# Field products of an edge sort laid tile by tile, with the source-block one-hot made a second time

### What does this kernel compute?

```python
edge_index = jnp.stack([src, dst])
x = _layernorm(x + _L0_gnn_ref(x, edge_index, ...))          # two sums over neighbours
x = _layernorm(x + _L1_gnn_ref(x, edge_weight, src, dst, ...))  # two weighted means over neighbours
x = _layernorm(x + _L2_gnn_ref(x, src, dst, ...))            # sums weighted by degree
x = _layernorm(x + _L3_gnn_ref(x, edge_index, ...))          # an MLP on every edge, mean over edges
```

```python
edge_feat = jnp.concatenate([x[i], x[j] - x[i]], axis=-1)
h = jax.nn.relu(edge_feat @ W1 + b1)
messages = jax.nn.relu(h @ W2 + b2)
out = jax.ops.segment_sum(messages, j, num_segments=N_NODES)
```

### Which lines change?

`fields` changes its order to tile, field, bucket: the 100 columns of a tile are one run. `marks` is in the order bucket, tile, so the products are no longer made from it. Instead DVE makes the source-block one-hot once more in the new order (from the ramp of bucket numbers and the tile's source blocks), straight into the first field's place, multiplies it by the target row into the second field's place and then by the source row in place: three instructions where two stood, each waiting for the one before on a new semaphore, `hot_fields`. For these, the three numbers of each edge have to stand as pairs of equal halfwords: ACT makes `rec_pairs` for each block (`pair_records`), with a new semaphore `pairs_made` on which the fields wait. `rec_pairs` lies in the tail of `tab`, and `grid_b` and `grid_t` move up by 100 halfwords.

```diff
         fields = halfwords(SORT_AT + 4 * MARKS_B + R_B, 2 * TPB * BUCKETS)\
-            .rearrange("p (f n k) -> p f n k", k=TPB, f=2)
+            .rearrange("p (k f n) -> p k f n", k=TPB, f=2)
...
+        rec_pairs = tail[:, 200:200 + 12 * TPB].rearrange("p (a k t two) -> p a k t two", a=2, k=3, two=2)
...
+            def pair_records(i):
+
+                if i >= 2:
+                    act.wait_ge(ranked, i - 1)
+                nc.scalar.copy(rec_pairs[:, i % 2, :, :, :],
+                               recs[:, :, i * TPB:(i + 1) * TPB].unsqueeze(3).to_broadcast([P, 3, TPB, 2]))\
+                    .then_inc(pairs_made, 1)
...
                 for g in range(QUADS):
                     n = (p - MEAN1) * QUADS + g
...
+                    if 2 * n + 1 < BLOCKS:
+                        pair_records(2 * n + 1)
                     if 0 <= 2 * n - 1 < BLOCKS:
                         keep_slots(2 * n - 1)
...
                     if 2 * n < BLOCKS:
                         keep_slots(2 * n)
+                    if 2 * n + 2 < BLOCKS:
+                        pair_records(2 * n + 2)
                     act.wait_ge(w_used, PIECES * (n + 1))
...
                 if i >= 1:
                     dve.wait_ge(placed, i)
-                for f in range(2):
-                    v.tensor_tensor(along(fields[:, f, :, :]), along(h), by_tile(i, 1 + f), ALU.mult)
+                dve.wait_ge(pairs_made, i + 1)
+                of = [along(fields[:, :, f, :]) for f in range(2)]
+                pair = [each(rec_pairs[:, i % 2, k], BUCKETS) for k in range(3)]
+                v.tensor_tensor(of[0], ramp(iota_c[:, :], TPB), pair[0], ALU.is_equal).then_inc(hot_fields, 1)
+                dve.wait_ge(hot_fields, 2 * i + 1)
+                v.tensor_tensor(of[1], of[0], pair[2], ALU.mult).then_inc(hot_fields, 1)
+                dve.wait_ge(hot_fields, 2 * i + 2)
+                v.tensor_tensor(of[0], of[0], pair[1], ALU.mult)
...
                 for k in range(TPB):
                     last = mm(bank(3)[:, P:P + 2 * BUCKETS], rank_hot[:, k, :],
-                              fields[:, :, :, k].rearrange("p f n -> p (f n)"), start=k == 0, stop=k == TPB - 1,
+                              fields[:, k, :, :].rearrange("p f n -> p (f n)"), start=k == 0, stop=k == TPB - 1,
```

More of the change, by code:

```diff
@@ L312, in build @@
         base_s = tail[:, 0:4 * BUCKETS].rearrange("p (a n two) -> p a n two", a=2, two=2)
-        grid_b = tail[:, 532:532 + 4 * BUCKETS].rearrange("p (a n) -> p a n", a=2)
-        grid_t = tail[:, 732:732 + 2 * P].rearrange("p (a n) -> p a n", a=2)
+        rec_pairs = tail[:, 200:200 + 12 * TPB].rearrange("p (a k t two) -> p a k t two", a=2, k=3, two=2)
+        grid_b = tail[:, 632:632 + 4 * BUCKETS].rearrange("p (a n) -> p a n", a=2)
+        grid_t = tail[:, 832:832 + 2 * P].rearrange("p (a n) -> p a n", a=2)
         pieces = halfwords(0, PIECE_SLOTS * PIECE * QUAD * P).rearrange("p (a n) -> p a n", a=PIECE_SLOTS)
@@ L417, in build @@
             ends_fetched = [sem(f"ends_fetched{s}") for s in range(2)]
+            pairs_made, hot_fields = sem("pairs_made"), sem("hot_fields")
             marked, base_summed, base_kept = sem("marked"), sem("base_summed"), sem("base_kept")
@@ L1829, in scalar_dense @@
                 part_turn(p, NBANK - 1)
+            act.wait_ge(recs_laid, RCH)
+            pair_records(0)
             for p in (MEAN1, MEAN2):
@@ L2066, in each, with by_tile @@
                 return pair.unsqueeze(2).to_broadcast([P, pair.shape[1], columns // 2, 2])
-            def by_tile(i, k):
-                return recs[:, k, i * TPB:(i + 1) * TPB].rearrange("p (t two) -> p t two", two=2).unsqueeze(1)\
+            def by_tile(i):
+                return recs[:, 0, i * TPB:(i + 1) * TPB].rearrange("p (t two) -> p t two", two=2).unsqueeze(1)\
                     .to_broadcast([P, BUCKETS, TPB // 2, 2])
@@ L2082, in mark @@
                 node(v.tensor_tensor(along(h.rearrange("p (n k) -> p n k", k=TPB)), each(iota_c2[:, :, :], TPB),
-                                     by_tile(i, 0), ALU.is_equal))
+                                     by_tile(i), ALU.is_equal))
                 v.tensor_tensor_scan(runs[:, i % 2, :], h, h, 0.0, ALU.add, ALU.max).then_inc(marked, 1)
```

### What does the profiler show before the change?

The page is one execution under the profiler, slowest core; times in us unless marked ns, Lnnn a source line. Parts: engine busy times, 40 slices in busy tenths (PEclk is TensorE's granted clock), DMA queues, the critical chain, the costliest instruction groups (busy, mean ns, idle before and its releaser), DMA issues.

```text
span 4643.3 us, 114063 instructions
## 1 busy us (share of the span) xinstructions
PE 3997.5 (86%) x50334; PEld 2800.5 (60%) x50335; DVE 3106.1 (67%) x4602; ACT 1642.2 (35%) x3679; POOL 188.2 (4%) x187
## 2 busy tenths in 40 slices
PE   1666666666888888899999899998999999999999
PEld 1555555555666678844444444444997777777776
DVE  3877777776666643375766777775346777777777
ACT  1666666663555520000000000000004444444444
POOL 5111111100000000000000000000000000000000
PEclk7778777878999999988888788787999999999999
DMA  2888888786989987686676576665974444444442
GB/s 47 262 262 256 263 265 262 252 256 212 286 272 284 283 301 275 227 330 256 256 269 232 195 271 269 240 268 229 347 268 157 142 148 141 145 141 150 142 141 89
DMA packets 533794, 1055.48 MB, mean 227 GB/s; under 512 B 36624, under 2 KB 440656, under 8 KB 492848
## 3 DMA queue, kind: packets, MB, share of 16 engines
q1 hardware_dynamic: 525104, 1031.11, 64.1%
q0 software_dynamic: 8192, 16.99, 1.5%
HBM read 730.46 MB, written 317.56 MB: 226 GB/s over the span
## 4 chain that ended last, share of the span: by engine, by line
PE 70%; ACT 12%; DVE 10%; issue 7%; POOL 1%; DMA 1%; DVEq 0%; ACTq 0%; SPq 0%; POOLq 0%
PE acc L2419 15%; PE acc L2378 8%; PE acc L2351 7%; PE acc L2507 6%; ACT arena L1785 6%; PE acc L2486 5%; PE acc L2493 4%; PE acc L2461 4%; PE acc L2520 4%; PE acc L739 3%; PE acc L743 3%; ACT a_line L688 2%; ACT w_line L688 2%; PE acc L2504 2%; PE acc L719 2%
## 5 line engine op out<-in xcount | busy, mean ns | idle before, releaser
L2419 PE MATMUL acc<-arena,tab 128*64 128x512 f32 (+1 forms) x2548 | 739.5, 684 | 3.1 <-DMA arena<-w_d 1.6
L743 PE MATMUL acc<-hot_c,hot_s 64*128 64x50 bf16 x12544 | 467.0, 201 | 160.0 <-issue 159.8
L739 PE MATMUL acc<-hot_c,hot_s 64*128 64x100 bf16 x6272 | 460.4, 227 | 128.5 <-issue 77.1
L688 ACT CAST a_line<-acc 128x392 bf16<-128x392 f32 x784 | 438.4, 561 | 368.8 <-PE acc L743 365.9
L743 PEld LDWEIGHTS acc<-hot_c,hot_s 64*128 64x128 bf16 x12544 | 424.8, 109 | 170.4 <-issue 170.1
L739 PEld LDWEIGHTS acc<-hot_c,hot_s 64*128 64x128 bf16 x6272 | 345.8, 102 | 242.0 <-issue 164.5
L2419 PEld LDWEIGHTS acc<-arena,tab 128*64 128x64 f32 x2548 | 223.7, 163 | 411.8 <-issue 399.7
L688 ACT COPY w_line<-acc 128x392 f32<-128x392 f32 x784 | 447.2, 572 | 0.0
L2378 PE MATMUL acc<-tab,arena 128*128 128x192 bf16 x4802 | 438.6, 255 | 6.4 <-DVE r L1936 3.4
L2378 PEld LDWEIGHTS acc<-tab,arena 128*128 128x128 bf16 x4802 | 417.3, 102 | 17.1 <-issue 5.6
L2223 DVE SCALAR_TENSOR_TENSOR arena<-acc,arena 128x512 f32<-128x512 f32 (+1 forms) x343 | 217.4, 634 | 301.2 <-ACT arena L1871 295.2
(11 more groups left out here) (264 smaller groups left out, 5766.6 us busy)
## 6 DMA issues: line engine op xcount, KB each, us to landing
arena<-w_d SPq DMA_DIRECT2D x168, 1792.0 KB, 8.0
w_d<-w_line SPq DMA_DIRECT2D x49, 3136.0 KB, 17.2
arena<-a_d SPq DMA_DIRECT2D x98, 1568.0 KB, 8.1
arena<-grid_d SPq DMA_DIRECT2D x294, 512.0 KB, 3.7
a_d<-a_line SPq DMA_DIRECT2D x49, 1568.0 KB, 5.9
at_d<-arena SPq DMA_DIRECT2D x49, 1536.0 KB, 11.0
arena<-at_d SPq DMA_DIRECT2D x84, 896.0 KB, 6.6
arena<-w_d SPq DMA_DIRECT2D x14, 448.0 KB, 3.4
```

The source lines that it names most:

```text
L688: ins = nc.scalar.copy(to[:, :, :, i * WG:(i + 1) * WG], of[:, :, m, 0:BLOCKS, :])
L739: mm(to[h], hot_s[rows_of, o, j, :], hot_c[rows_of, o, j:OCT + 3 * j + 1:OCT + 2 * j, :], start=k == 0, stop=True, skip_group_check=True)
L743: last = mm(to[h][:, CW:], hot_s[rows_of, o, j, :], hot_c[rows_of, o, OCT + 3 * j + part, :], start=False, stop=True, skip_group_check=True)
L2419: last = mm(bank(6 + n % 2)[half, 0:cols], table[:, s * D:(s + 1) * D], w_pieces[:, i % W_SLOTS, d * QUAD * P:d * QUAD * P + cols], start= ...
```

### How fast was the old version?

| what | us |
|---|---|
| median of 3 runs (4640.12 to 4647.3) | 4644.3 |
| the profiled execution | 4645.1 |
| its span | 4643.3 |
| PE busy in the span | 3997.5 (86%) |
| DVE busy | 3106.1 (67%) |
| ACT busy | 1642.2 (35%) |
| mean granted clock of PE, 1 is full | 0.878 |
| all place matmuls (L2351), 1764 of them | 337.2 |
| products of the pieces (L2419), 2548 records | 739.5 |

### Faster or slower?

Run time went down by 5.2%.

The changed kernel takes **4403.0 us** (median of five runs, 4398.3 to 4432.8) against 4647.3 before (five runs too): a ratio of **0.948** with a 95% interval of 0.945 to 0.951. The forecast was 4421, the range 4385 to 4500.

What follows compares the result with a forecast made beforehand. PE was taken to bound the two mean passes (1256.9 us), DVE afterwards: 874.3 + 38.6 + 60 + 60 = 1033 us, 224 less, so 4645.1 - 224 = 4421 us; range 4385 to 4500.

Steps and rivals of the forecast that it cites:

- The place: PE's 36 matmuls of 100 columns per block: 1.8 us instead of 6.81, 245 us less on PE.
- rival A: PE's place: new weights don't fit under 100 columns, 4.3 us a place; +39 us, 4460; chance 0.09.
- The clock: PE's pieces behind a place run slow; most of 125 us expected back, at least nothing.
- DVE's third instruction: DVE's fields: three instructions of 1090 ns replace two, +1.23 us a block, 60 us more.
- What is late next: Mean passes after the change: DVE is last, needing 973 us before four named waits; PE waits 40 to 120 us.
- The remaining waits: DVE's waits in the mean passes: 30 us for q, 15 for the sums, 15 for the table, 60 in all.
- the handovers: DVE's idle time in the mean passes outside the four named waits: handovers and small waits, 38.6 us.
- Rival B: DVE's field instructions turn slow on output in runs of 50: 137 us more, 4558; chance 0.08.
- Rival C: PE's place stays at 6.81 us, the step of 36 not pacing it: +15 us, 4660; chance 0.04.
- The DMA: Piece transfers: 30.4 us a quad, just under DVE's 31.5, so nothing was added.

Runs made afterwards that it cites:

- four-fold place: The changed kernel with each place's dense matmuls issued four times (144 instead of 36): 4551.3 us, ratio 0.978.
- first experiment: The kernel before with only PE's place reading runs of 100 columns, DVE's two products kept (results wrong): 4353.6 us, ratio 0.937.

### Why was the prediction right?

**The place.** I took 50 ns a matmul from two ends, 43 by columns and 56 by the nearest row. It is (1.80 - 0.21)/35 = 45 ns at the full clock, near the lower end, and 82 in the few places at half. The place is 1.73 us where the prediction has 1.8; with DVE last in a plain quad, the difference was hidden there.

**The weight loads (rival A).** It did not come. The place's matmuls, each with a new load, start 45 ns apart at the full clock, 1.73 us for 36 with the step to the next piece. The Trainium skill ("TensorE: Matmul & The Clock Gate", section LDWEIGHTS) gives such a load as columns / 1.2, by which 128 columns are an estimated 107 ns. Taken as the step of back-to-back matmuls, as the prediction took it for rival A, this does not agree with the trace, and the measurement decides. The load's own record shrank from 119 ns at the median to 98, so the record did not give its price either.

**The clock.** I expected most of 125 us back and gave nothing as the lower end. The four-fold place shows 104 to 114 by itself. In the changed kernel PE is busy for 887.7 us, where the prediction has 974 with nothing regained and 850 with all: some 86 us came back, at a granted clock of 0.91. That is less than DVE's 929.1, so DVE was last all the same.

**DVE's third instruction.** Priced at 1090 ns from two groups of other shapes, 60 us with its waits. The three are 1096 to 1097; busy time rose by 54.8, and the block is 15.72 against 15.74.

**What is late next.** DVE, as forecast: PE's 54.0 us of waiting for the rank one-hot lie in the 40 to 120 that were named, and a plain quad takes 32.0 (2128.79 to 2160.81). The first experiment shows it directly: 57.4 us less on DVE, 55.0 less in the stage.

**The remaining waits.** 30, 15 and 15 us were estimates without a row; they are 27.8, 13.0 and 11.0. That each came so close is luck as far as the record goes: the bounds were 0 and 214 for the three. With the stage of 1033 in the prediction against 1021.9 the difference of 11 is 5 from DVE's instructions (54.8 for 60), 8 from these waits (51.8 for 60) and 2 the other way from the handovers (41.0 for 38.6). The profiled execution then is 4645.1 - 235.0 = 4410, and 4432.8 with the 20 us ahead of the sum passes and 3 in them; the median run is 7 below the 4410.

**What was mis-sized, without harm.** Rival B's price: 2.02 us for a "slow form" on DVE, from fp32 rows. The form in the kernel, with its output in runs of 50, is as fast as a packed one. But where neighbours of the output are scattered the price is 8.3 us, four times as much, and 3.5 for a scattered input. Had the change been written with scattered products, the forecast would have been off by some 600 us. Rival C's +15 was 7 when tried: DVE's idle time in other waits, for the sums and the table, swallowed what I let through in the 26 blocks in which DVE did not wait for the place.

**The DMA.** Seven pieces at 30.4 us a quad were put just under DVE's 31.5. The pieces take longer to land, 9.2 us at the median instead of 8.0, and the mean share is 0.79, but PE waits for a piece 2.2 us in the whole stage.

### What carries over to other kernels?

When a layout is strided for one engine and packed for the other, price the step on every engine that could carry it, and give it to the one with idle time: here a step costs TensorE 5.1 us a block and its clock, VectorE 7.2 us for each scattered write or 2.4 for each strided read, and ScalarE, idle for nine tenths of the stage, 3.6 us that nearly all hide (9.3 us of waits in 49 blocks). Making a one-hot once more in the wanted order (1.1 us) can be cheaper than moving the one that is there. And when a tight engine gets faster, work out the next engine's own busy time before counting the gain: of 290 us that were open here, 55 went to the instruction that bought them.

### What did the runs show of the hardware?

- TensorE's moving bf16 operand: 100 columns take 44 to 46 ns at steps of 1 and 2 halfwords (82 at half clock), 91 at 4 and 177 to 187 at 8 to 36. At 4 and at 36 it is the same at either clock level; for the steps between, that is not shown. A new 128x128 weight load with every matmul is hidden in the 44 to 46 ns.
- Being busy did not keep the clock: 6.81 us of 36 strided matmuls left the next piece at 0.50, 6.61 us of 144 dense matmuls left it at 1.00.
- VectorE, 1800 bf16 elements in a product: 1.10 us packed; 2.2, 4.2 and 8.0 to 8.4 when written at steps of 2, 4 and 8 or more; 2.03, 2.03 and 3.3 to 3.5 when read so. ScalarE's copy of as many: 8.4 when written scattered, 3.6 when read across. Writing across is more than twice as dear as reading across on both.
- Beside scattered writes the rank one-hot that follows them on VectorE took 2770 instead of 2550 ns; why was not tried.
